# A chain of sparse layers, sparse attention and LoRA experts on one core: the main loop of the attention stage written as a loop of the engines instead of one straight line

## The chip, the core and the metric

The kernel runs on one core of a Trainium2 chip. The core has five engines that run their own instruction streams and meet at semaphores: TensorE (PE; its weight loads are shown as PEld), VectorE (DVE), ScalarE (ACT), GpSimd (POOL) and SyncE (SP), which here issues all transfers. The metric is the device time in microseconds of one execution; it is the median of three runs.

## The reference

The input x is 2 x 1024 tokens of 512 numbers. Four layers follow, each as x = x + layernorm(layer(layernorm(x))).

```python
x = x + _layernorm(_L0_attn_ref(_layernorm(x), w1, w2, b2, sparse_mask))   # masked linear layer and gelu
x = x + _layernorm(_L0_ffn_ref(_layernorm(x), gate, up, down, ...))        # 4-bit gated layer, 1376 wide, with low-rank parts
x = x + _layernorm(_L1_attn_ref(_layernorm(x), wq, wk, wv, wo))            # 32 heads of 16, 8 key heads
x = x + _layernorm(_L1_ffn_ref(_layernorm(x), A, B, Wr, br))               # 8 LoRA experts of rank 16, softmax router

# inside _L1_attn_ref
chunk_max = padded.reshape(b, N_HEADS, s, n_chunks, CHUNK).max(axis=-1)    # best score of each 16 keys
_, topk_idx = jax.lax.top_k(chunk_max, k_top)                              # 8 chunks are kept
allowed = causal & (tok_mask | init_mask | recent_mask)                    # plus the first and the last 128 keys
attn = softmax(where(allowed, scores, NEG)); out = attn @ v @ wo.T
```

## The kernel before

The program is five stages, each a block of its own: `setup_and_sparse`, `gated`, `project`, `attention` and `output_and_routed`. The change is in `attention` alone.

There the work is cut into 16 groups (2 sequences x 8 key heads; 4 query heads share one key head) of 8 tiles of 128 queries, 128 tiles in all. Two tiles make a unit. A unit passes through a pipeline that is four units deep: its queries are turned, then PE makes their scores (`score`, L1209 and L1212, into three banks) while DVE takes the best of each chunk out of them and chooses (`choose`: L1363, L1377, L1380, L1409 to L1419), then PE turns the masks (`turn_mask`, L1197), then it makes the masked scores (`masked_score`, L1222 to L1228, two banks) that ACT exponentiates (`exponent`, L1302), and weighs the values with them (`weigh`, L1241). POOL writes the masks' last parts (L1449, L1455). A block of 8 units is two groups, and is called a turn here; `body(t, u)` writes unit u of turn t, and the turns differ only in the values that semaphores are awaited for and, on SP, in addresses. `schedule` sets the order of PE's and ACT's pieces in a unit.

`over_units` calls `body` for the first four units, which fill the pipeline, and then for 8 turns of 8 units. In the kernel before both are Python loops, so each engine's program is one straight line of 68 units, and each awaited value is a constant in it. SP's loop over the turns (from L1136) is of the same kind.

Two other stages already have loops of the engines: `gated` (`over_groups`, a `Fori` of three rounds and a last round written out, L547 to L550) and `project` (L868 for PE). In these a value that depends on the round is made in a register of the engine's sequencer, which is the part that reads instructions and hands them to the engine. `Count` holds such values for DVE's waits on its own earlier work: `settle` fixes the count before a loop, `enter` makes the base of a round, and `leave` goes on behind the loop.

Of the kernel before, what the change touches and what calls it, by code (L numbers as in the profile page):

```python
# [32 lines left out]
SEQ_TILES = SEQ // P  # L33
# [7 lines left out]
GQ = HEADS // KV  # L41
# [14 lines left out]
GROUPS = BATCH * KV  # L56
# [921 lines left out]
def attention(nc, m, s, dram):  # L978
# [15 lines left out]
    CLOSES = 3  # L994
# [32 lines left out]
    dve_seq = Count(s("d_dve_seq"))  # L1027
# [43 lines left out]
    def ring_of_close(g, place):  # L1071

        last = isinstance(g, int) and g == GROUPS
        return g * RING + ((0 if last else score_at[2 * place + 1]) + place - CLOSES)
# [42 lines left out]
            places += [(f, ("turn_k", Step(t, 2 * u + 4), half)) for f, half in ((0.55, 0), (0.9, 1))]  # L1117
        return [x for _, x in sorted(places, key=lambda x: x[0])]

    def over_units(body):  # L1120


        for u in range(4):
            body(0, u)
        for t in range(GROUPS // 2):
            for u in range(4, SEQ_TILES + 4):
                body(t, u)

    with nc.Block() as block:
        @block.sync  # L1130
        def _(sp):
            def load_rows(g, p):
                sp.dma_start(staged[p].rearrange("p (v r) -> p v r", r=WIDE)[:, :, 0:ROWS],
                             dram["rows"][ds(g, 1)].squeeze(0).rearrange("p (v r) -> p v r", r=ROWS)).then_inc(staged_in[p], 16)

            def load_v(g, p):  # L1136
                sp.dma_start(v_staged[p], m.arena[:, ds(g * (SEQ_TILES * 32) + V_AT, SEQ_TILES * 32)]).then_inc(v_in[p], 16)

            def store(g, p):
                sp.wait_ge(reduced, ring_of_close(g + 1, CLOSES - 1) + 4)  # L1140
                sp.dma_start(m.arena[:, ds(g * (SEQ_TILES * GQ * HD) + O_AT, SEQ_TILES * GQ * HD)], o_staged[p]).then_inc(stored[p], 16)

            for p in range(2):
                load_rows(p, p)
                load_v(p, p)
            load_last_weights(sp, m, dram)
            for t in range(GROUPS // 2 - 1):
                for p in range(2):
                    sp.wait_ge(top_turned, t * 2 * TT + (p + 1) * TT)
                    load_rows(t * 2 + (2 + p), p)  # L1150
                    sp.wait_ge(summed, t * 2 * BK + ((p + 1) * BK + PROBS))
                    load_v(t * 2 + (2 + p), p)
                    store(t * 2 + p, p)
            for p in range(2):
                store(GROUPS - 2 + p, p)
            for p in range(2):
                sp.wait_ge(stored[p], 16 * (GROUPS // 2 + 1))

        @block.tensor
        def _(pe):  # L1160
# [115 lines left out]
            turn_k(0, 0, 0, 1, False)  # L1276
            for k in range(2):
                turn_q(Step(0, k))
            over_units(body)

        @block.scalar
        def _(act):
# [7 lines left out]
            def keep_q(st):  # L1290
                act.wait_ge(top_turned, st.g * TT + (3 + st.at))
                act.activation(query_aug[st.slot][0:WIDE, :], turn_bank[0:WIDE, 0:N], ACT.Copy).then_inc(top_kept, 1)  # L1292
# [29 lines left out]
                keep_k(0, 0, half)  # L1322
            for k in range(2):
                keep_q(Step(0, k))
            over_units(body)

        @block.vector
        def _(dve):
# [99 lines left out]
                for st in front[1:]:  # L1428
                    choose(st)

            over_units(body)

        @block.gpsimd
        def _(pool):
# [24 lines left out]
            def body(t, u):  # L1459
                for st in stages(t, u)[0]:  # L1460
                    mask_parts(st)

            over_units(body)


def load_last_weights(sp, m, dram):

    sp.dma_start(m.f32(WOT_AT, DC * D), dram["woT"]).then_inc(m.last_in, 16)
    sp.dma_start(m.f32(LOWW_AT, DC * LOW_N), dram["low_w"]).then_inc(m.last_in, 16)
    sp.dma_start(m.f32(LBT_AT, D), dram["lora_BT"]).then_inc(m.last_in, 16)  # L1470
    sp.dma_start(m.f32(BR_AT, LORA_H)[0:1, :], dram["br"].rearrange("(a h) -> a h", a=1)).then_inc(m.last_in, 16)
# [319 lines left out]
```

## Time and profile before

| | us |
|---|---|
| Median of 3 runs (lowest, highest) | 1422.83 (1420.85, 1424.94) |
| Profiled execution: its time | 1420.85 |
| Profiled execution: its span | 1419.1 |
| PE busy | 1258.2 (89%) |
| DVE busy | 963.6 (68%) |
| ACT busy | 807.4 (57%) |
| POOL busy | 345.8 (24%) |

The span runs from the first to the last instruction that the profiler saw. Busy time is that in which an engine had at least one instruction under way. The page also cuts the span into 40 slices and gives the busy share of each in tenths:

```profile
PE   8957999999999699489999999999999999977995
DVE  5885655656564344388888888888888888842653
ACT  2524633536151266357777777777777777763553
PEclk9985999999999899779999999999999999998996
```

The attention stage is the long even stretch from slice 17 to slice 36. Its 8 turns begin with the first score of a unit, and the first of them begins at 641.5 us.

### The profile page before, as it was taken

To read this page: it belongs to the slowest core of one execution; us is meant where nothing else is said; L and a number is where in the kernel's file an instruction comes from. 1 tells how busy PE (TensorE), PEld (TensorE's weight loads), DVE (VectorE), ACT (ScalarE), POOL (GpSimd) and SP (SyncE) were. 2 spreads that over 40 slices of the span, in tenths; PEclk is the share of its full clock that TensorE was granted. 3 is DMA by queue.
4 is the path that set the end of the run, shared out by engine and by line. 5 is a ranking of instruction groups with operands and counts; after the bars stand their busy time and mean duration, and the time that the engine had idled before them with its cause. 6 is when DMAs were issued, how large, how long until landed. Compare 5 with 4: busy or idle time off the path is not lost. (4 is left out here: it accounts for less than half of the span.)

```text
span 1419.1 us, 30396 instructions
## 1 busy us (share of the span) xinstructions
PE 1258.2 (89%) x10398; PEld 692.9 (49%) x10494; DVE 963.6 (68%) x3106; ACT 807.4 (57%) x1541; POOL 345.8 (24%) x877
## 2 busy tenths in 40 slices
PE   8957999999999699489999999999999999977995
PEld 3423444444444355245555555555555555544563
DVE  5885655656564344388888888888888888842653
ACT  2524633536151266357777777777777777763553
POOL 3430000000000333222222222222222223212664
PEclk9985999999999899779999999999999999998996
DMA  9401000000000044611011111101111110002221
GB/s 331 176 1 44 1 1 0 0 0 0 0 0 1 6 83 83 121 30 27 6 23 27 27 27 27 27 6 27 24 27 27 27 27 13 2 9 60 69 73 45
DMA packets 144965, 53.47 MB, mean 38 GB/s; under 512 B 133516, under 2 KB 135692, under 8 KB 144192
## 3 DMA queue, kind: packets, MB, share of 16 engines
q1 hardware_dynamic: 144832, 51.74, 16.0%
q8 instruction: 78, 1.28, 0.4%
q14 instruction: 55, 0.45, 0.1%
HBM read 29.19 MB, written 12.06 MB: 29 GB/s over the span
## 5 line engine op out<-in xcount | busy, mean ns | idle before, releaser
L1302 ACT ACTIVATE arena<-bank 128x512 f32<-128x512 f32 x576 | 337.6, 608 | 160.7 <-PE bank L1222 75.3
L1363 DVE TENSOR_REDUCE arena<-bank 128x32 f32<-128x512 f32 x528 | 338.9, 679 | 66.5 <-PE bank L1209 53.5
L1209 PE MATMUL bank<-arena 96*128 96x512 f16 (+3 forms) x832 | 226.7, 321 | 7.3 <-DVE arena L1363 3.0
L1222 PE MATMUL bank<-arena 113*128 113x512 f16 x576 | 216.7, 386 | 9.9 <-ACT arena L1302 6.2
L1241 PE MATMUL bank<-arena 128*32 128x128 f32 x4608 | 165.7, 277 | 16.0 <-ACT arena L1302 15.8
L1455 POOL TENSOR_SCALAR arena<-arena 128x128 bf16<-128x128 bf16 x384 | 143.8, 374 | 140.8 <-DVE arena L1418 119.7
L585 PE MATMUL bank<-arena 128*128 128x512 f16 (+1 forms) x704 | 170.0, 385 | 0.0
L1241 PEld LDWEIGHTS bank<-arena 128*32 128x32 f32 x4608 | 114.1, 109 | 51.2 <-ACT arena L1302 27.8
L597 PE MATMUL bank<-arena 128*128 128x512 f16 (+1 forms) x528 | 118.2, 386 | 3.1 <-ACT arena L657 3.1
L1449 POOL TENSOR_TENSOR arena<-arena 128x4 f16<-128x4 f32 x128 | 27.4, 214 | 352.8 <-DVEq L1398 333.9
L585 PEld LDWEIGHTS bank<-arena 128*128 128x128 f16 (+1 forms) x704 | 71.1, 101 | 84.5 <-issue 4.9
L1209 PEld LDWEIGHTS bank<-arena 96*128 96x128 f16 x832 | 77.0, 98 | 68.2 <-DVE arena L1363 23.5
L1212 PE MATMUL bank<-arena 128*128 128x128 bf16 x512 | 107.0, 222 | 0.0
L735 DVE SCALAR_TENSOR_TENSOR arena<-bank,arena 128x512 f32<-128x512 f32 (+1 forms) x88 | 65.5, 748 | 56.3 <-PE bank L585 55.3
L210 POOL TENSOR_TENSOR arena<-arena 128x1 f32<-128x1 f32 x32 | 7.8, 244 | 383.8 <-DVE arena L206 383.3
L666 ACT ACTIVATE arena<-bank 128x512 f32<-128x512 f32 (+1 forms) x88 | 52.5, 596 | 76.6 <-PE bank L581 76.5
L1222 PEld LDWEIGHTS bank<-arena 113*128 113x128 f16 x576 | 54.7, 97 | 76.2 <-ACT arena L1302 50.8
L597 PEld LDWEIGHTS bank<-arena 128*128 128x128 f16 (+1 forms) x528 | 52.0, 99 | 69.1 <-issue 6.6
L1292 ACT ACTIVATE arena<-bank 96x512 f16<-96x512 f32 x128 | 78.0, 609 | 10.4 <-PE bank L1169 10.4
L1296 ACT ACTIVATE arena<-bank 49x512 f16<-49x512 f32 x128 | 75.8, 592 | 6.8 <-PE bank L1197 3.6
L1377 DVE MAX8 arena<-arena 128x8 f32<-128x40 f32 (+5 forms) x384 | 75.6, 199 | 5.6 <-DVE arena L1363 0.5
L1380 DVE MATCH_REPLACE8 arena<-arena 128x40 f32<-128x40 f32 (+5 forms) x384 | 68.0, 188 | 0.0
(175 smaller groups left out, 2005.0 us busy)
## 6 DMA issues: line engine op xcount, KB each, us to landing
arena<-arena SPq DMA_DIRECT2D x32, 256.0 KB, 2.9
arena<-qk_rows SPq DMA_DIRECT2D x16, 480.0 KB, 5.9
qk_rows<-arena SPq DMA_DIRECT2D x16, 384.0 KB, 3.6
arena<-in_x SPq DMA_DIRECT2D x4, 1024.0 KB, 12.4
out<-arena SPq DMA_DIRECT2D x16, 256.0 KB, 2.1
arena<-in_down_qT SPq DMA_DIRECT2D x1, 2816.0 KB, 25.9
arena<-in_up_qT SPq DMA_DIRECT2D x1, 2752.0 KB, 18.4
arena<-in_gate_qT SPq DMA_DIRECT2D x1, 2752.0 KB, 31.3
```

What stands on the lines that cost most here:

```text
L585: last = pe.matmul(m.banks[k][0:r, :], W[k][:, dc * INNER + i * P:dc * INNER + i * P + r], part[:, dc * G * P:(dc + 1) * G * P], start=par ...
L597: last = pe.matmul(m.banks[6 + t % 2][:, :], left[0:r, t * P:(t + 1) * P], right[0:r, :], start=i == 0 and n == 0, stop=i == IT - 1 and n ...
L1209: last = pe.matmul(bank[:, at:at + k1 - k0], query_aug[st.slot][0:WIDE, h * P:(h + 1) * P], key_aug[st.p][0:WIDE, k0:k1], start=True, stop ...
L1212: last = pe.matmul(bank[:, at + k1 - k0 - P:at + k1 - k0], m.ident_bf, m.causal, start=False, stop=True)
L1222: last = pe.matmul(bank[:, :], key_aug[st.p][0:KROWS, j * P:(j + 1) * P], query_aug[st.slot][0:KROWS, :], start=True, stop=not extra)
L1241: last = pe.matmul(sums[st.k % 2][32 * h:32 * h + 32, :], v_staged[st.p][:, j * 32:(j + 1) * 32], probs[u % PROBS][:, h * P:(h + 1) * P], ...
L1292: act.activation(query_aug[st.slot][0:WIDE, :], turn_bank[0:WIDE, 0:N], ACT.Copy).then_inc(top_kept, 1)
L1296: act.activation(query_aug[st.slot][MASK_AT:KROWS, :], turn_bank[MASK_AT:KROWS, 0:N], ACT.Copy).then_inc(mask_kept, 1)
L1302: act.activation(probs[u % PROBS], back_bank[u % 2][:, :], ACT.Exp, scale=float(HD) ** -0.5).then_inc(probs_ready, 1)
L1363: dve.tensor_reduce(out=cm[:, number * per:(number + 1) * per], in_=score_bank[bank_of_score(front, number)][:, :].rearrange("p (c d) -> p ...
L1377: dve_seq.mark(dve.max(out=tp[:, h * TOPK:(h + 1) * TOPK], in_=chunks(cm, h)))
L1455: last = pool.tensor_scalar(out=chunk_diag[st.slot][:, h * P:(h + 1) * P], in0=m.ident_bf, scalar1=own_dropped[p4][:, h:h + 1], scalar2=NE ...
```

## The change

`over_units` now takes the engine. It writes the first four units as before, then one `Fori` of that engine with 7 rounds whose body is a turn, and then the last turn written out. DVE's own counter is carried through the loop by `settle`, `enter` (with the number of marks in a turn) and `leave`. SP's loop over the turns becomes a `Fori` too. No operation on data is added or removed, and their order is the same on each engine. Line numbers above 1117 move by up to 8.

```diff
--- before.py
+++ after.py
@@ -1117,14 +1117,22 @@
             places += [(f, ("turn_k", Step(t, 2 * u + 4), half)) for f, half in ((0.55, 0), (0.9, 1))]
         return [x for _, x in sorted(places, key=lambda x: x[0])]
 
-    def over_units(body):
+    def over_units(eng, body, seq=None, per=0):
 
 
         for u in range(4):
             body(0, u)
-        for t in range(GROUPS // 2):
+        if seq:
+            seq.settle()
+        with eng.Fori(0, GROUPS // 2 - 1) as t:
+            if seq:
+                seq.enter(t, per)
             for u in range(4, SEQ_TILES + 4):
                 body(t, u)
+        if seq:
+            seq.leave(GROUPS // 2 - 1)
+        for u in range(4, SEQ_TILES + 4):
+            body(GROUPS // 2 - 1, u)
 
     with nc.Block() as block:
         @block.sync
@@ -1144,7 +1152,7 @@
                 load_rows(p, p)
                 load_v(p, p)
             load_last_weights(sp, m, dram)
-            for t in range(GROUPS // 2 - 1):
+            with sp.Fori(0, GROUPS // 2 - 1) as t:
                 for p in range(2):
                     sp.wait_ge(top_turned, t * 2 * TT + (p + 1) * TT)
                     load_rows(t * 2 + (2 + p), p)
@@ -1276,7 +1284,7 @@
             turn_k(0, 0, 0, 1, False)
             for k in range(2):
                 turn_q(Step(0, k))
-            over_units(body)
+            over_units(pe, body)
 
         @block.scalar
         def _(act):
@@ -1322,7 +1330,7 @@
                 keep_k(0, 0, half)
             for k in range(2):
                 keep_q(Step(0, k))
-            over_units(body)
+            over_units(act, body)
 
         @block.vector
         def _(dve):
@@ -1428,7 +1436,7 @@
                 for st in front[1:]:
                     choose(st)
 
-            over_units(body)
+            over_units(dve, body, dve_seq, 2 * CLOSES + 2 * (SEQ_TILES - 2) * (2 * GQ + 1))
 
         @block.gpsimd
         def _(pool):
@@ -1460,7 +1468,7 @@
                 for st in stages(t, u)[0]:
                     mask_parts(st)
 
-            over_units(body)
+            over_units(pool, body)
 
 
 def load_last_weights(sp, m, dram):
```
What stands in an engine's program does change. The first place is PE's program in the middle of a turn. Before: a masked score that waits for ACT (`d_probs`), a score that waits for DVE (`d_reduced`), the turning of a mask and the weighing of three tiles.

```order
L1222 MATMUL bank3<-arena 128x512 [waits d_probs]
L1209 MATMUL bank0<-arena 128x512 [waits d_reduced]
L1197 MATMUL bank5<-arena 113x128 [waits d_minus,d_mask,d_top_kept,d_mask_kept]
L1197 MATMUL bank5<-arena 113x128 x3
L1241 MATMUL bank6<-arena 32x128 [waits d_ot,d_probs]
L1241 MATMUL bank6<-arena 32x128 x11
```
Now the same pieces (their lines are L1230, L1217, L1205 and L1249 now):

```order
L1228 REGISTER_ALU
L1230 MATMUL bank3<-arena 128x512 [waits d_probs]
L1213 REGISTER_ALU
L1217 MATMUL bank0<-arena 128x512 [waits d_reduced]
L1198 REGISTER_ALU [waits d_mask_kept]
L1201 REGISTER_ALU [waits d_top_kept]
L1205 MATMUL bank5<-arena 113x128 [waits d_mask,d_minus]
L1205 MATMUL bank5<-arena 113x128 x3
L1249 MATMUL bank6<-arena 32x128 [waits d_ot,d_probs]
L1249 MATMUL bank6<-arena 32x128 x11
```
Each awaited value is made by a REGISTER_ALU ahead of its user. A wait named beside a REGISTER_ALU is carried by the sequencer there. In a turn PE's program has 716 matmuls in both kernels; before it has 100 instructions that the sequencer handles alone (waits), and now 260 (194 REGISTER_ALU, 13 of the kind ISA, which sets several registers, and 53 waits), and one branch. For DVE it is 98 before and 219 now, for ACT 72 and 185, for POOL 12 and 41.

The second place is where one turn ends and the next begins on PE. Before, the weighing of a tile is followed by the next turn's first scores.

```order
L1241 MATMUL bank7<-arena 32x128 [waits d_probs]
L1241 MATMUL bank7<-arena 32x128 x11
L1209 MATMUL bank0<-arena 128x512 [waits d_reduced,d_top_kept]
L1209 MATMUL bank1<-arena 128x512 [waits d_reduced]
L1212 MATMUL bank1<-arena 128x128
L1222 MATMUL bank3<-arena 128x512 [waits d_probs,d_mask_kept]
```
Now the loop's counter and its branch stand there; L1127 is the line of `Fori`. The branch leads back to the loop's first instruction 6 times, and the seventh time the program goes on.

```order
L1241 REGISTER_ALU
L1249 MATMUL bank7<-arena 32x128 [waits d_probs]
L1249 MATMUL bank7<-arena 32x128 x11
L1127 REGISTER_ALU
L1127 COMPARE_AND_BRANCH
```
The third place is DVE's program where `choose` ends and the next tile's first reduction begins. Before: L1409 finds the chosen chunks among the tile's own, L1413 writes masks, L1418 adds up, and the last two rows belong to the next tile.

```order
L1409 SCALAR_TENSOR_TENSOR arena<-arena 128x32 [waits d_dve_seq]
L1413 TENSOR_SCALAR arena<-arena 128x4x24
L1418 TENSOR_REDUCE arena<-arena 128x4 [waits d_minus,d_dve_seq]
L1419 SCALAR_TENSOR_TENSOR arena<-arena 128x4x8
L1363 TENSOR_REDUCE arena<-bank0 128x32 [waits d_scored,d_minus]
L1363 TENSOR_REDUCE arena<-bank1 128x32 [waits d_scored]
```
Now the same (L1417, L1421, L1426, L1427 and L1371):

```order
L1417 SCALAR_TENSOR_TENSOR arena<-arena 128x32 [waits d_dve_seq]
L1421 TENSOR_SCALAR arena<-arena 128x4x24
L111 REGISTER_ALU
L1425 REGISTER_ALU [waits d_dve_seq]
L1426 TENSOR_REDUCE arena<-arena 128x4 [waits d_minus]
L1427 SCALAR_TENSOR_TENSOR arena<-arena 128x4x8
L1370 REGISTER_ALU [waits d_minus]
L1371 TENSOR_REDUCE arena<-bank0 128x32 [waits d_scored]
L1371 TENSOR_REDUCE arena<-bank1 128x32 [waits d_scored]
```
The wait of the small reduction for DVE's own earlier work (`d_dve_seq`) has gone from the reduction to the REGISTER_ALU ahead of it.

## Rows read from the trace of the kernel before

**Rows 1.** Windows, two of the eight turns: busy us of each engine (instructions), PEclk, DMA.
```profile
core 0: us, PE busy (x) PEld busy (x) DVE busy (x) ACT busy (x) POOL busy (x), PEclk, DMA share, GB/s
...
806.10:888.20 82.10, 76.49 (x996) 46.60 (x1004) 69.85 (x284) 60.81 (x124) 21.40 (x64) 1.00 0.15 24
...
1135.00:1217.10 82.10, 76.49 (x996) 46.61 (x1004) 69.86 (x284) 60.81 (x124) 21.40 (x64) 1.00 0.10 18
```
**Rows 2.** Waits within one turn (806.1:888.2): who waited <- for whom, total, times, longest.
```profile
ACT arena L1302 <- PE bank L1222: 9.3, 10, 1.2
PEld bank L1222 <- ACT arena L1302: 5.9, 24, 0.4
DVE arena L1363 <- PE bank L1209: 5.7, 8, 1.7
...
PEld bank L1209 <- DVE arena L1363: 2.2, 12, 0.2
PEld bank L1241 <- issue: 2.1, 6, 0.4
PEld bank L1182 <- issue: 2.1, 2, 1.0
PEld bank L1197 <- issue: 1.9, 6, 0.4
...
PEld bank L1209 <- issue: 1.6, 8, 0.2
PEld bank L1222 <- issue: 1.6, 8, 0.2
```
**Rows 3.** Sequencer instructions of the loop in `gated` (L548): ns min/median/max, first to last start.
```profile
L548 PEldq ALU_OP  x3: 32/32/32, 221.5 to 386.0; - x3
L548 PEldq COMPARE_BRANCH  x3: 76/213/231, 221.6 to 386.1; - x3
...
L548 DVEq COMPARE_BRANCH  x3: 50/63/67, 230.3 to 394.8; - x3
```
**Rows 4.** Timeline of DVE, end of the first round of `gated` (start us, us).
```profile
230.19 0.17 DVE L230 COPY arena<-arena 128x2 f32 x1 [0.16 <-DVE arena L228]
230.83 1.41 DVE L735 SCALAR_TENSOR_TENSOR arena<-bank,arena 128x512 f32<-128x512 f32 x2 [0.46 <-issue]
```
**Rows 5.** Timeline of DVE, from the last looped round of `gated` to the written-out one.
```profile
394.72 0.17 DVE L230 COPY arena<-arena 128x2 f32 x1 [0.16 <-DVE arena L228]
394.99 1.41 DVE L735 SCALAR_TENSOR_TENSOR arena<-bank,arena 128x512 f32<-128x512 f32 x2
```
**Rows 6.** DMA of 214:400, two rounds of the loop in `gated`, all queues.
```profile
DMA packets 0, 0.00 MB, mean 0 GB/s; under 512 B 0, under 2 KB 0, under 8 KB 0
```
**Rows 7.** DMA queues of one turn (806.1:888.2): packets, MB, share of 16 engines.
```profile
q8 instruction: 9, 0.15, 0.8%
q14 instruction: 5, 0.04, 0.2%
```
**Rows 8.** DMA issues: KB each, median us to landing.
```profile
arena<-arena SPq DMA_DIRECT2D x16, 128.0 KB, 2.0
```
**Rows 9.** Timeline of PE where one turn ends and the next begins (888.2).
```profile
887.44 0.86 PE L1241 MATMUL bank<-arena 128*32 128x128 f32 x24 [0.46 <-ACT arena L1302]
888.23 0.61 PE L1209 MATMUL bank<-arena 96*128 96x512 f16 x2
```
**Rows 10.** Timeline of DVE, the end of `choose` for one tile.
```profile
804.04 0.56 DVE L1377 MAX8 arena<-arena 128x8 f32<-128x24 f32 x3
804.74 0.09 DVE L1380 MATCH_VALUE_LOAD arena<-arena 128x8 f32 x1
...
805.28 0.17 DVE L1380 MATCH_REPLACE8 arena<-arena 128x24 f32<-128x24 f32 x1
805.48 0.19 DVE L1409 SCALAR_TENSOR_TENSOR arena<-arena 128x32 f32<-128x32 f32 x1
```
**Rows 11.** Windows in `gated`: a round, two pauses of PE and what follows each (columns as rows 1).
```profile
225.30:308.40 83.10, 78.83 (x355) 35.67 (x354) 49.42 (x88) 36.89 (x60) 2.94 (x8) 0.98 0.00 0
...
229.60:231.60 2.00, 0.00 (x0) 0.00 (x0) 1.23 (x5) 0.00 (x0) 0.00 (x0) 1.00 0.00 0
232.50:236.00 3.50, 3.50 (x10) 1.28 (x9) 1.38 (x2) 1.58 (x4) 0.00 (x0) 0.51 0.00 0
...
312.70:314.70 2.00, 0.00 (x0) 0.00 (x0) 1.26 (x5) 0.00 (x1) 0.00 (x0) 1.00 0.00 0
314.70:318.00 3.30, 3.27 (x16) 1.48 (x17) 2.08 (x3) 2.64 (x5) 0.00 (x0) 1.00 0.00 0
```
**Rows 12.** Waits of SP's queue within one turn (806.1:888.2).
```profile
SPq L1137 <- PE bank L1241: 65.2, 2, 32.6
```
## The prediction, written before the changed kernel had run

> **What bounds the kernel now.** I read the 40 slices first: from slice 17 to 36 PE stands at 9 and nothing else does. Then the windows, cut at the first score of each turn. The turns repeat almost exactly: 82.1 and 82.3 us, with PE busy 76.5, DVE 69.9, ACT 60.8 and POOL 21.4, at full clock [rows 1]. The reader should see that PE has 5.6 us without a matmul in a turn and that DVE is next with 12. Then the waits of one turn: ACT and DVE wait for PE in long pieces, PE for them in short ones, 5.9 us in 24 pieces for ACT's exponentials and 2.2 us in 12 for DVE's reductions on the weight loads' side [rows 2]. So PE sets the pace and the others are fed by it. Last the gaps named issue in the same view, where PE's loads waited for nothing that the profile shows: 6, 2, 6, 8 and 8 of them, 30 in a turn, 9.3 us together on the loads' side, most of it under a matmul that still runs [rows 2]. These are the places where the sequencer is late, and the change gives the sequencer more to do.
>
> **What the change takes away.** No operation on data, and no transfer. The instruction code that ACT, POOL and SP stream in falls, but all of the other engines' code is 5 blocks in a turn, 0.2% of the DMA engines [rows 7]. I find nothing to gain there: 0.
>
> **What it adds inside a turn.** PE's sequencer goes from 100 instructions of its own to 260 in a turn. What one costs is not its recorded 32 ns [rows 3] but the time until the next can follow. In rows 2 the gap ahead of L1222, with one wait instruction ahead of most of them, is 1.6/8 = 0.20 us, that ahead of L1197, with two, 1.9/6 = 0.32. I take 0.11 us for each. 160 more are 17.6 us of the sequencer in a turn of 82, so it is not full. They cost time only where the sequencer has no lead over the array.
> - Of the added instructions 111 stand ahead of a single score or masked score, most of which are 512 columns wide. In a run of those the array takes longer over a matmul than the sequencer over one such instruction, so they are covered. If the cover is gone, right behind a wait that ended late, the next load starts up to 0.11 later.
> - Upper bound: each of the 30 issue gaps [rows 2] grows by 0.1: 3.0 us in a turn. Lower bound: 0, since nothing is removed. I take 0.8, near the lower end, because the weight loads' gaps of 9.3 us [rows 2] exceed even the whole 5.6 us in which PE has no matmul [rows 1], so most of a lengthened gap still lies under a matmul.
> - DVE: 138 register instructions, mostly ahead of a reduction or a maximum, run while the previous 0.68 us reduction runs. The exposed ones are those where a wait moved from an instruction to the sequencer: the small reduction L1418, 12 times a turn. A wait on the sequencer costs 0.74 - 0.60 = 0.14 us from the end of the MAX8 run (804.04 + 0.56) to the next instruction; one on the instruction itself 805.48 - 805.45 = 0.03 [rows 10]. So 12 x 0.11 = 1.3 us a turn at most. DVE has 12 idle in a turn and 5.7 of it waiting for PE's scores [rows 1, 2], so nearly all is absorbed: bounds 0 and 1.3, taken 0.2.
> - ACT and POOL: their register instructions lie under exponentials and under waits for PE and DVE: 0; if ACT's were open they would lengthen the 24 pieces of rows 2, which the upper bound above is wide enough for.
> - SP: its loop waits for PE 65.2 of 82 us [rows 12], so slower issue is covered: 0.
>
> Sum: 1.0 us a turn in 7 turns: 7.0 us (bounds 0 and 30).
>
> **What it adds between turns.** 6 times each engine jumps back. Two cases.
> - The code is still there. The loop in `gated` shows it: between 214 and 400 us, with the jumps at 221.6 and near 305, no packet of any queue moves [rows 6], and PE's branch takes 0.21 us [rows 3]. On DVE the jump costs 0.64 us from COPY to the next operation [rows 4] against 0.27 where the loop is left [rows 5], 0.37 us more. So 0.4 us a jump, hidden or not.
> - The code has to be fetched. A turn pulls in 9 blocks of 0.15/9 = 16 KB [rows 7] for some 2100 loads, matmuls and waits [rows 1], so a block holds about 235 instructions. The new body is 2008 + 261, 9 to 10 blocks. The `gated` round is 354 loads and 355 matmuls [rows 11], about 3 blocks, and that is the largest body that the trace shows to stay. I take it that 9 or 10 blocks do not stay (three in four). A fetch is then: 0.8% x 16 x 82.1 / 9 = 1.17 us of transfer [rows 7], plus what a small transfer needs at the least. 128 KB from on-chip memory land in 2.0 us [rows 8]; 8 KB for each of 16 engines take 0.6 of it at the same rate, which leaves 1.4. Estimate: 2.6 us.
>
> The Trainium skill has this as a rule (Runtime: NRT & Kernel Launch, Instruction fetch mechanics): PE's instruction memory holds 2048 instructions and the other engines' 512, it is filled in order, and a "taken branch whose target isn't in the current 2-page window forces a DMA fetch". Taken literally the 3 blocks of the `gated` loop would be fetched again too, and the trace shows none [rows 6], so the window is not two pages on PE; by the page's size for PE a body of 2269 is too large and the jump costs a fetch, as in the second case, 15 us in all.
>
> So a jump on PE: 0.4 for the branch and the first register instructions, 2.6 for the fetch, less the lead. The lead is at most the run of L1241 that ends the turn, 0.86 us [rows 9]; I take 0.5. 2.5 us each. DVE jumps at about the same moment and is idle there anyway, ACT too: 0, and up to 1 each if their fetch ends later than PE's. 6 x 2.5 = 15.0 us. Bounds: 6 x 0 (all under the last burst) and 6 x 4 = 24.
>
> A pause of PE can also cost clock. In `gated` a 2.0 us pause is followed by 3.5 us at a granted 0.51, which is the 1.2 GHz level, and another of the same length by none at all [rows 11]. One lowered stretch costs 3.5 x 0.5 = 1.7 us; over 6 pauses 0 to 10 us, taken 1.
>
> **The sum.** 7.0 + 15.0 + 1.0 = 23.0 us, two thirds of it in the jumps. On the profiled execution, 1420.85 us (span 1419.1 and 1.75 around it), this gives 1443.9. That execution lies 2.0 below the median of the runs, 1422.83, so the median should be 1445.8, forecast 1446.
>
> **The rivals.**
> - The body stays resident. For: the `gated` loop does [rows 6], and where the code stays the jump is 0.4 at most. Against: three times as many blocks. 7.0 + 6 x 0.3 = 9: 1432.
> - The sequencer is the bound. For: 30 issue gaps in a turn, and 0.11 us for each added instruction. Against: they lie under matmuls. Then 3.0 to 4.3 us a turn with DVE's, 7 x 3.6 = 25, plus 16 for the jumps: 1464.
> - Faster than before: the issue gaps are in part late instruction blocks, and a loop whose code stays removes them. For: 9 blocks in a turn come in while PE works [rows 7], and the gaps have no releaser. It decides if code stays and if the gaps follow the blocks. Against: 30 gaps for 9 blocks, and turns alike to 0.2 us. The gain is at most what is left of PE's 5.6 us after ACT's share, about 1.5 us in 6 turns: -9, and with half of the register cost 1418.
> - The change leaves the pace as it is, because PE's lead covers jumps and register work alike: within 4 us, 1423 to 1427.
>
> **How the numbers follow.** Forecast (a fetch at each jump, register work mostly covered) 0.50; resident 0.17; sequencer the bound 0.20; no change 0.08; faster 0.05. The likeliest case alone spans 1437 to 1456. The range goes from 1428, which takes in the resident case, to 1468, which takes in most of the sequencer's; what is left out is the last two cases and the tail above. A difference counts from 0.3%, 4.3 us, about what a measurement of this kernel can tell. Faster 0.05, within it 0.08, slower 0.87.
>
> **What would show it.** In the windows of the changed kernel the seven looped turns should be 83.3 us plus a jump, the written-out last one as before. At each of the 6 jumps the timeline of PE should show one pause of 2 to 3 us, named issue, and the instruction queue one block just inside it; 9 to 10 blocks in every turn. If pauses are under 0.5 and the queue is silent in the loop, the code stayed and the forecast is too high. If the pauses are as said and a turn between them is 85 us or more, with many more or longer gaps named issue on PE's loads, the register work was not covered. If the slices of PEclk fall inside the stage, the clock term was too small. A shorter turn would refute the whole.

## The result, and the profile after

| | us |
|---|---|
| Before, median of 4 runs (lowest, highest) | 1421.84 (1419.50, 1424.94) |
| After, median of 4 runs (lowest, highest) | 1458.94 (1456.79, 1461.99) |
| Ratio, 95% interval | 1.0261 (1.0231 to 1.0291) |
| Profiled execution after: time, span | 1461.08, 1459.3 |

The loops cost 37.1 us. The forecast was 1446 with a range of 1428 to 1468: the sign and the range held, the size came out at 37 instead of 23. The span that the prediction gave to its likeliest case alone, 1437 to 1456, did not hold the result.

First the page of the profile of the changed kernel: the slices of PE and of its granted clock, the two instruction queues, and the group of the scores (L1217 now, L1209 before).

```profile
PE   8957999999998798499899898998989989987995
...
PEclk9985999999999899589999999999999999998996
...
q8 instruction: 95, 1.56, 0.4%
q14 instruction: 92, 0.75, 0.2%
...
L1217 PE MATMUL bank<-arena 96*128 96x512 f16 (+3 forms) x832 | 233.7, 330 | 28.0 <-issue 19.4
```

The same lines of before:

```profile
q8 instruction: 78, 1.28, 0.4%
q14 instruction: 55, 0.45, 0.1%
...
L1209 PE MATMUL bank<-arena 96*128 96x512 f16 (+3 forms) x832 | 226.7, 321 | 7.3 <-DVE arena L1363 3.0
```

PE's row of tenths, even at 9 before, now has an 8 wherever a slice holds a border between turns. The scores had 7.3 us of idle time ahead of them and have 28.0 now, 19.4 of it named issue. More instruction code is fetched: 17 packets more on q8, 37 more on q14. The clock row still reads 9 all through the stage, and it misleads: the execution's mean granted clock fell from 0.950 to 0.936. Windows cut at the first score of each turn show where (columns as [rows 1]):

```profile
730.46:817.76 87.30, 78.21 (x992) 48.15 (x1005) 70.41 (x284) 61.03 (x124) 21.33 (x64) 0.98 0.14 23
817.76:906.98 89.22, 79.25 (x992) 48.95 (x1004) 70.62 (x284) 61.15 (x124) 21.36 (x64) 0.96 0.14 23
...
996.34:1085.41 89.07, 79.55 (x992) 48.91 (x1004) 70.62 (x284) 61.24 (x124) 21.34 (x64) 0.96 0.14 23
```

A turn takes 87.3 us or some 89 instead of the 82.1 to 82.3 of [rows 1]. PE does the same work but is busy 1.7 to 3.1 us longer, nearly all of it by the lower clock (in the first looped turn, at full clock, it is busy 0.3 us longer). DVE, ACT and POOL are busy within 0.8 us of before.

The timeline of PE at one border, beside [rows 9] (start us, us, then the idle time ahead of it in brackets):

```profile
817.77 0.60 PE L1217 MATMUL bank<-arena 96*128 96x512 f16 x2 [3.23 <-issue]
```

Two views of the same jump: the branch on PE's sequencer, and the queues between the branch and the first new instruction, 813.9 to 815.5 and 815.5 to 817.7:

```profile
L1127 PEldq COMPARE_BRANCH  x1: 3616/3616/3616, 813.9 to 813.9; - x1
...
q8 instruction: 1, 0.02, 4.3%
q14 instruction: 2, 0.02, 3.3%
...
q14 instruction: 2, 0.02, 2.7%
```

The branch that took 0.21 us in `gated` [rows 3] takes 3.62 us here. One block for PE passes in the first 1.6 us of it (4.3% of 16 engines x 1.6 us = 1.10 us on one engine), and after that nothing moves on q8. What fills the other 2.5 us of the branch the trace does not show.

The clock behind two jumps, in windows of 3.3 to 3.4 us:

```profile
730.60:733.90 3.30, 3.30 (x13) 1.58 (x13) 1.61 (x3) 1.82 (x5) 0.00 (x0) 0.50 0.03 7
...
819.30:822.70 3.40, 2.41 (x11) 1.32 (x11) 3.15 (x7) 2.25 (x6) 0.00 (x0) 0.50 0.01 2
822.70:826.10 3.40, 3.40 (x34) 2.03 (x32) 1.71 (x5) 1.90 (x4) 0.00 (x0) 0.50 0.01 2
826.10:829.50 3.40, 3.34 (x43) 2.09 (x43) 2.27 (x14) 1.85 (x4) 0.22 (x1) 1.00 0.02 5
```

After the first jump the array runs at 0.50, which is the 1.2 GHz level, for one such stretch, after the second for two. The turn behind the short one takes 87.3 us, that behind the long one 89.2. Behind the six jumps it is one stretch twice and two stretches four times.

Last, the first looped turn, which no jump precedes, from its first score to its last weighing, before and after, and the issue gaps ahead of the turned masks in it (1.9 us in 6 before, as in [rows 2]):

```profile
641.49:723.05 81.56, 75.91 (x972) 46.00 (x980) 69.31 (x281) 60.24 (x124) 21.39 (x64) 1.00 0.15 24
...
644.08:726.26 82.18, 76.19 (x972) 47.00 (x980) 69.79 (x281) 60.26 (x124) 21.34 (x64) 1.00 0.14 24
...
PEld bank L1205 <- issue: 2.9, 8, 0.5
```

At full clock and with no jump behind it the looped turn takes 0.6 us more. This is the register work: the gaps in which PE's sequencer is late have grown, from 1.9 us in 6 to 2.9 us in 8 ahead of the turned masks.

**The bill.** The profiled execution of the change is 40.2 us longer than that of before. Of these 2.6 lie ahead of the turns (the first score comes at 644.08 us instead of 641.49); over the profiled executions of all the kernels here that moment lies anywhere from 640.67 to 646.14 us, so it is no cost of the loops. The other 37.6 us lie between the first score and the last weighing of the seventh turn:

- Pauses, 19.8 us. From the start of a turn's last weighing to the next turn's first score there are 3.98 to 4.20 us at the six jumps, 0.80 before. The page's row has 19.4.
- Register work, 5.2 us. Inside, the seven turns of before take 81.34 to 81.56 us each. A looped turn at full clock takes 82.18, as above and in experiment 4. Seven times 82.18 are 5.2 us more than those seven together.
- Clock, 12.6 us. This is what the inside of the seven looped turns takes over 82.18: 1.0 in the two turns in which the clock stood low for 3.4 us, 2.8 to 3.1 in three of the four with 6.8 us, and 1.7 in the last, whose low stretch had begun in the pause. This part differs between executions: counted in the same way it is 7 us in experiment 1 and 8 us in experiment 9.

The Trainium skill (TensorE: Matmul & The Clock Gate, HAM oscillation) prices a throttled stretch at its time times 1 - 1.2/2.4, so at half. By that an estimate for the 34 us of low clock in these turns is 17 us. The turns show 12.6: a part of the low stretches falls into pauses and into other time in which the array waits.

### The profile page after: what moved, and what is told of

Same layout as the page of the kernel before. It is cut to its first block and busy times, and to the rows that moved or that the text cites. A ratio compares the mean times of both kernels' runs of the same rounds, so it can differ in the third digit from the quotient of the medians.

```text
span 1459.3 us, 33504 instructions
## 1 busy us (share of the span) xinstructions
PE 1277.0 (88%) x10398; PEld 707.8 (49%) x10494; DVE 967.9 (66%) x3106; ACT 809.2 (55%) x1541; POOL 345.1 (24%) x877
## 5 line engine op out<-in xcount | busy, mean ns | idle before, releaser
L1371 DVE TENSOR_REDUCE arena<-bank 128x32 f32<-128x512 f32 x528 | 339.3, 679 | 96.7 <-PE bank L1217 63.2
L1217 PE MATMUL bank<-arena 96*128 96x512 f16 (+3 forms) x832 | 233.7, 330 | 28.0 <-issue 19.4
L1230 PE MATMUL bank<-arena 113*128 113x512 f16 x576 | 222.0, 395 | 9.6 <-ACT arena L1310 6.2
L1249 PE MATMUL bank<-arena 128*32 128x128 f32 x4608 | 167.2, 279 | 16.0 <-ACT arena L1310 15.8
L1249 PEld LDWEIGHTS bank<-arena 128*32 128x32 f32 x4608 | 115.3, 110 | 51.6 <-ACT arena L1310 28.8
L1217 PEld LDWEIGHTS bank<-arena 96*128 96x128 f16 x832 | 78.2, 99 | 88.4 <-issue 34.0
L1230 PEld LDWEIGHTS bank<-arena 113*128 113x128 f16 x576 | 55.8, 99 | 75.6 <-ACT arena L1310 37.6
```

What stands on the lines that cost most here:

```text
L1217: last = pe.matmul(bank[:, at:at + k1 - k0], query_aug[st.slot][0:WIDE, h * P:(h + 1) * P], key_aug[st.p][0:WIDE, k0:k1], start=True, stop ...
L1230: last = pe.matmul(bank[:, :], key_aug[st.p][0:KROWS, j * P:(j + 1) * P], query_aug[st.slot][0:KROWS, :], start=True, stop=not extra)
L1249: last = pe.matmul(sums[st.k % 2][32 * h:32 * h + 32, :], v_staged[st.p][:, j * 32:(j + 1) * 32], probs[u % PROBS][:, h * P:(h + 1) * P], ...
L1371: dve.tensor_reduce(out=cm[:, number * per:(number + 1) * per], in_=score_bank[bank_of_score(front, number)][:, :].rearrange("p (c d) -> p ...
```

## The experiments

My theory after the result was that PE's fetch and the clock that falls after it make the whole loss. The rivals were that the register work pays, that VectorE's or ScalarE's jumps pay, and that the fetch could have been hidden.

**1. Only PE loops.** The other engines run their turns written out, by a second function that unrolls as before; SP too.

```diff
-            over_units(act, body)
+            over_units_straight(act, body)
```
(the same for `dve` and `pool`)

> Only PE's turns are a loop; ACT, DVE, POOL and SP keep their straight line with constants. Theory A (PE's six jumps, each with a fetch of code of some 3.6 us and a stretch of lowered clock behind it, make the loss): the whole of it stays, +35 to +38 us over the kernel before. Theory B (register instructions of all engines, or the jumps of ACT and DVE, carry a share): clearly less, +15 to +28.

Measured: 1455.89 us, ratio 1.0237 (1.0208 to 1.0265); 33.6 us over the kernel before, which was 1422.31 in this set of runs. One turn and the page's row of the scores:

```profile
819.19:906.40 87.21, 78.27 (x993) 48.67 (x1006) 70.19 (x284) 61.03 (x124) 21.21 (x64) 0.98 0.14 23
...
L1225 PE MATMUL bank<-arena 96*128 96x512 f16 (+3 forms) x832 | 232.0, 327 | 26.9 <-issue 18.6
```

PE's loop alone makes nine tenths of the loss, with the same pauses (18.6 us) and a lowered clock behind each, here for 3.4 us five times and for 6.8 us once; by the bill's way of counting the clock is 7 us of this profiled execution. That is 1.4 us under the window of A, and above that of B. The first looped turn, ahead of any jump, takes 82.25 us inside, 0.7 more than before, so PE's register work is in it too. What it does not tell is whether the others' loops are free, or only hidden behind PE's.

**2. All loop but PE.**

```diff
-            over_units(pe, body)
+            over_units_straight(pe, body)
```

> All engines but PE loop; PE keeps its straight line. Theory A: no difference from the kernel before, within 3 us, though DVE and ACT jump and may fetch. Theory B: +8 to +20 us.

Measured: 1462.18 us, ratio 1.0280 (1.0251 to 1.0308); 39.9 us over before, more than the whole change. Both theories fell, and mine by most: the loops that I had costed at nothing cost as much by themselves. The timeline of DVE at a border, DVE's branch and its next two sequencer instructions in that stretch (L1127, L1378), the page's row of the scores, and a turn:

```profile
815.11 0.18 DVE L1435 SCALAR_TENSOR_TENSOR arena<-arena 128x32 f16<-128x32 f32 x1
820.48 1.89 DVE L1379 TENSOR_REDUCE arena<-bank 128x32 f32<-128x512 f32 x3 [5.20 <-issue]
...
L1127 DVEq COMPARE_BRANCH  x1: 72/72/72, 815.1 to 815.1; - x1
...
L1127 DVEq FUSED_REGOPS  x1: 63/63/63, 818.0 to 818.0; - x1
...
L1378 DVEq FUSED_REGOPS  x1: 69/69/69, 820.4 to 820.4; - x1
...
L1225 PE MATMUL bank<-arena 96*128 96x512 f16 (+3 forms) x832 | 233.3, 329 | 32.9 <-DVE arena L1379 29.1
...
815.29:903.90 88.61, 78.72 (x996) 47.91 (x1004) 70.56 (x284) 61.13 (x124) 21.38 (x64) 0.96 0.13 23
```

DVE's record of the branch is short (72 ns), and the wait stands behind it: the loop's first instruction comes 2.9 us after the branch, the second 2.4 us later still. PE, whose scores need DVE's reductions out of the way, waits 29.1 us for them in all. Two stops in a row look like two blocks fetched one after the other. In the first looped turn, ahead of any jump, PE needs the 81.56 us of before: the register work of DVE, ACT and POOL costs nothing there. q14's packets are of 8 KB (92 packets, 0.75 MB), half of q8's.

**3. Seven loops of one round.** PE, DVE, ACT and POOL never jump backwards; SP keeps its loop. The expectation takes it that every register instruction of the change is there.

```diff
-        with eng.Fori(0, GROUPS // 2 - 1) as t:
+        for r in range(GROUPS // 2 - 1):
+            with eng.Fori(r, r + 1) as t:
```

> Seven loops of one round each take the place of the one loop of seven on ACT, DVE, POOL and PE, so that every register instruction of the changed kernel is there and no engine jumps back. Theory A: the kernel before within 3 us (0 to 0.4 us a turn). Theory B, the register work: 7 times 1 to 5 us, +7 to +35 us.

Measured: 1422.05 us, ratio 1.0002 (0.9987 to 1.0017). PE's seven branches take 0.07 us each, since none is taken. A turn, and what PE's sequencer does for the scores in a turn of the change and then in a turn here:

```profile
805.00:887.30 82.30, 76.69 (x996) 46.76 (x1007) 70.06 (x285) 60.80 (x124) 21.23 (x64) 1.00 0.14 24
...
L1213 PEldq ALU_OP  x68: 32/32/36, 817.8 to 900.1; - x68
...
L1213 PEldq EVENT_SEMAPHORE  x16: 51/51/51, 806.2 to 881.8; - x16
```

The turn is that of [rows 1], and so is the code: with one round the awaited values are constants again. In a turn PE's sequencer handles 1 register instruction of the kind ALU_OP and 100 waits, where the change has 194 and 53; the whole execution has 30595 records, before 30396, the change 33504. So this run has neither the jumps nor the register work of these four engines. It shows that the two together make the loss, and does not tell them apart. What tells them apart are turns with the register work and no jump ahead: the first of the change and of experiment 1, the second of each pair in experiment 4, and all of experiment 6.

**4. A body of two turns.** Three rounds, so two jumps, and the last two turns written out.

```diff
-        with eng.Fori(0, GROUPS // 2 - 1) as t:
+        with eng.Fori(0, (GROUPS // 2 - 1) // 2) as r:
```

> The loop's body is two turns, three rounds, and the last two turns are written out: two jumps in place of six, the same register work a turn in six turns. Theory A: 2 x (3.9 + 1.7 to 3.4) = +11 to +15 us. Theory B: the register work of six turns stays and only jumps go: +25 us or more.

Measured: 1437.74 us, ratio 1.0111 (1.0082 to 1.0141): 15.4 us over before for two jumps. A second turn of a pair, with no jump ahead of it (inside, from its first score to its last weighing):

```profile
723.69:805.87 82.18, 76.19 (x972) 47.01 (x980) 69.86 (x281) 60.26 (x124) 21.36 (x64) 1.00 0.14 24
```

That is the first turn of the change again, and the three others without a jump ahead take 82.18 to 82.19 us. The branches took 3.49 and 3.51 us, and behind the first the clock stayed down longer than behind any jump of the change:

```profile
808.70:818.90 10.20, 8.70 (x52) 4.58 (x53) 4.86 (x10) 4.87 (x10) 0.00 (x0) 0.50 0.02 6
```

Six looped turns of register work at some 0.7 us are 4.2 us. This leaves 5.6 us for each jump here, against (19.8 + 12.6)/6 = 5.4 us in the change by the bill. The rest of the loss follows the number of jumps taken.

**5. A shorter body on PE.** Does the code stay if the body is shorter? The weighing takes constants in place of its operands; first written out, then with PE's loop alone. What is left out is said in the expectation.

```diff
-                        last = pe.matmul(sums[st.k % 2][32 * h:32 * h + 32, :], v_staged[st.p][:, j * 32:(j + 1) * 32],
-                                         probs[u % PROBS][:, h * P:(h + 1) * P], start=j == 0, stop=j == st.i, tile_position=(0, 32 * h))
+                        last = pe.matmul(sums[st.k % 2][32 * h:32 * h + 32, :], ones32,
+                                         m.ident4[:, h * P:(h + 1) * P], start=j == 0, stop=j == st.i, tile_position=(0, 32 * h))
```

> All turns written out as before the change. The only edit: the weighing multiplies take constants of one 16-bit type on both sides in place of the values and the float32 probabilities, so each is one pass and two instructions instead of four; the output is then not the attention's. This run is the reference for the short body with a loop. Both theories expect less work on TensorE and a time below the kernel before, by up to about 100 us if the weighing's passes stand on the path; neither theory puts a number on it.

> The same constants in the weighing, and TensorE alone loops. Its body is 1693 instructions instead of 2269 (6.6 blocks of 256 instead of 8.9). Theory A (the instruction memory of TensorE holds some number of blocks between 3, which the short loop of the gated stage shows to stay, and 8.9, which is fetched anew each turn; a body that fits costs no fetch): the branch at each jump is followed by the next instruction within 0.5 us, queue q8 carries no packet between the second and the last turn, and the run is within 3 us of the straight reference. Theory B (a jump backwards over more than a few blocks throws everything away whatever the body's length): pauses of 3.4 to 3.8 us at each of six jumps, q8 busy at each, 20 to 40 us over the straight reference.

Measured: written out 1364.24 us, looped 1413.89, 49.7 more. Theory A of residency fell. The looped run, its branch and one border:

```profile
L1128 PEldq COMPARE_BRANCH  x7: 83/3476/3857, 716.6 to 1216.8; - x7
...
804.03 0.60 PE L1226 MATMUL bank<-arena 96*128 96x512 f16 x2 [3.38 <-issue]
```

A body of two thirds is fetched anew as well: 79 packets on q8 against 60 in its reference. The largest body seen to stay is still the 3 blocks of `gated` [rows 6]. The pauses are as long as before: from the last weighing to the first score 3.7 to 4.4 us, against 0.28 in the reference, 22.3 us more in all. Another 27.5 us are inside the turns. The first of these, ahead of any jump, is only 0.3 us longer; behind each jump the clock stands low for 6.8 or 10.2 us. The loss is 10 us above theory B's window.

**6. Work for the array during the fetch.** Six more float32 multiplies at the end of each of the first seven turns, whose result nobody reads: written out, then with PE's loop alone, then with all loops of the change.

```diff
+            def filled(t, u):
+                body(t, u)
+                if u == SEQ_TILES + 3 and not (isinstance(t, int) and t == GROUPS // 2 - 1):
+                    for _ in range(6):
+                        pe.matmul(m.banks[6][:, P:4 * P], m.ident, m.f32(CONST_AT, 3 * P), start=True, stop=True)
```

> All turns written out as before the change, with six more float32 multiplies of 128x384 at the end of each of the first seven turns on TensorE, whose results nobody reads. Reference for the next run. Each set keeps the array busy for about 3.8 us, so both theories expect 20 to 27 us over the kernel before, less what of it falls into time in which TensorE waited anyway.

> The same six extra multiplies at the end of each turn, and TensorE alone loops, so that the branch is met by the sequencer while the array still has work queued. Theory A (the pause of the fetch begins when the sequencer meets the branch, and the sequencer runs only as far ahead of the array as a short queue lets it, a microsecond or less): the array still stands for some 2.5 to 3.4 us at each jump, the clock is halved after each, and the run is 25 to 38 us over its straight reference, as without the extra multiplies. Theory B (the sequencer runs ahead by all of the extra work, so that the fetch is hidden under it and the clock is held): within 5 us of its straight reference.

> The whole change with the six extra multiplies at the end of each of the first seven turns on TensorE: all engines loop. Reference is the straight run with the same multiplies (1450.0 us); with TensorE's loop alone it was 1454.2. The extra multiplies give the array 4.1 us of queued work while the engines fetch. Theory A (each engine's fetch begins at its own branch and costs the path only what lasts beyond the queued work): VectorE's first reduction, 5.3 us after its branch, is late by 1 to 2 us, the clock is not halved, and the run is 5 to 18 us over its reference. Theory B (the fetches of VectorE and ScalarE hold back work that the array needs later in the turn, whatever it has queued at the border): 30 to 45 us over its reference.

Measured: 1449.99, 1454.17 and 1457.33 us. With this work in place PE's loop costs 4.2 us instead of 33.6, and all loops 7.3 instead of 37.1 (the third run's own before was 1424.10). PE's branch of the second run and its timeline at one jump, and then a turn of the first and of the second:

```profile
L1127 PEldq COMPARE_BRANCH  x1: 3892/3892/3892, 811.9 to 811.9; - x1
...
812.16 4.14 PE L1294 MATMUL bank<-arena 128*128 128x384 f32 x12
816.13 0.60 PE L1225 MATMUL bank<-arena 96*128 96x512 f16 x2
```
```profile
817.86:903.98 86.12, 81.37 (x1017) 48.88 (x1016) 69.91 (x284) 60.80 (x124) 21.22 (x64) 1.00 0.14 23
```
```profile
816.13:903.10 86.97, 81.94 (x1018) 50.04 (x1018) 70.02 (x284) 60.81 (x124) 21.22 (x64) 1.00 0.15 23
```

The fetch is no shorter, the branch takes 3.89 us here. But the sequencer met it at 811.9, before the array had begun the six multiplies, so all of them were queued ahead of it, and the array goes from them to the next turn's scores without a gap. The clock stays at 1.00. So the sequencer gets 4 us of work ahead of the array when nothing makes it wait; in the change it reaches the branch with nothing queued but the weighing that had just been released [rows 9]. Some 0.85 us a turn remain (86.12 against 86.97). They lie inside the turn: from the last weighing to the next first score both runs take 4.77 us at every border, while from the first score to the last weighing it is 82.15 to 82.33 us with the loop and 81.36 to 81.57 without. So PE's jump costs nothing here, and what is left of its loop is the register work, 5 us over seven turns in the profiled executions. In the third run PE waits 0.44 us for DVE at the same place, where it stood 4.4 us in experiment 2; the rest is covered too.

This is no way to win time: the six multiplies cost 25.3 us by themselves over the kernel before (1424.74 in this set of runs).

**7. One instruction more ahead of DVE's loop.** Experiment 2 with a semaphore instruction more (the two calls leave one record more in the trace, 32377 against 32376), so that the loop's first instruction is no longer the last of an 8 KB block.

```diff
+            for _ in range(2):
+                dve.sem_inc(m.turnstile, 1)
             over_units(dve, body, dve_seq, 2 * CLOSES + 2 * (SEQ_TILES - 2) * (2 * GQ + 1))
```

> As the run with every loop but TensorE's (1462.2 us), with one instruction more on VectorE ahead of its loop, which moves the loop's first instruction from the last place of one 8 KB block of code to the first place of the next. Theory A (VectorE's first reduction comes 5.3 us after its branch because two blocks are fetched one after the other, 2.8 and 2.35 us; TensorE waits for that reduction): the second fetch is gone, the first reduction comes about 3 us after the branch, and the run is 6 x 2.35 = 14 us shorter, more if the array's clock falls for less time after a shorter pause: 1438 to 1448 us. Theory B (the 5.3 us are the cost of VectorE's jump wherever its code lies, or ScalarE's fetch of 2.5 us sets the delay alone): within 4 us of 1462.

Measured: 1443.72 us, ratio 1.0139 (1.0122 to 1.0156), 18.5 us less than without it (20 by the two ratios, since the kernel before ran at 1424.10 in this set). DVE's border, its two sequencer instructions, PE's border, the page's row, and one turn (2.2 us of PE's pause is the border's, 15.8 the run's):

```profile
808.72 0.18 DVE L1435 SCALAR_TENSOR_TENSOR arena<-arena 128x32 f16<-128x32 f32 x1
811.88 1.29 DVE L1379 TENSOR_REDUCE arena<-bank 128x32 f32<-128x512 f32 x2 [2.97 <-issue]
...
L1127 DVEq FUSED_REGOPS  x1: 62/62/62, 811.6 to 811.6; - x1
L1378 DVEq FUSED_REGOPS  x1: 69/69/69, 811.8 to 811.8; - x1
...
812.62 0.61 PE L1225 MATMUL bank<-arena 96*128 96x512 f16 x1 [2.18 <-DVE arena L1379]
...
L1225 PE MATMUL bank<-arena 96*128 96x512 f16 (+3 forms) x832 | 230.9, 326 | 19.9 <-DVE arena L1379 15.8
...
895.93:981.50 85.57, 78.01 (x996) 47.49 (x1004) 70.49 (x285) 61.09 (x124) 21.40 (x64) 0.98 0.14 23
```

The second stop is gone: the two instructions follow each other within 0.2 us, where they were 2.4 apart, and PE waits 15.8 us for DVE instead of 29.1. The instruction queue q14 carries 86 packets instead of 92, one fewer for each jump, as it should if a jump fetches one block fewer. I put the remaining 5.2 us of the gain down to the clock (a turn at 0.98 instead of 0.96). So the place of a loop's start in the blocks of code was worth 18.5 us here.

**8. ACT, POOL and SP loop.** PE and DVE straight.

> ScalarE, GpSimd and SyncE loop; TensorE and VectorE run their turns written out. ScalarE fetches anew at each of six jumps (2.4 to 2.7 us in the run with every loop but TensorE's). Theory A (that fetch delays TensorE by itself, since TensorE waits for ScalarE's casts and exponentials at the border of two turns, and the array's clock falls after the pause): 6 x 2 to 2.6 us of delay and 0 to 20 us by the clock, 12 to 35 us over the kernel before. Theory B (VectorE's jump made the whole delay and ScalarE's lies beside it or is caught up within a unit): within 6 us of the kernel before.

Measured: 1425.68 us, ratio 1.0018 (1.0006 to 1.0031), 1.6 us over before. ACT at a border and one turn:

```profile
813.08 0.60 ACT L1318 ACTIVATE arena<-bank 128x512 f32<-128x512 f32 x1 [1.98 <-PE bank L1238]
...
811.32:894.30 82.98, 76.75 (x996) 46.52 (x1004) 70.05 (x284) 60.80 (x124) 21.22 (x64) 1.00 0.14 24
```

ACT is back 2.4 to 2.8 us after its branch, and the row's 1.98 is what it stood idle, and PE, which runs a few scores ahead, stands for 0.6. The clock holds. The profiled execution, the longest of ten at 1429.44 us, shows more than the medians: it is 4.5 us longer than before from the first score of the first turn to that of the last, 0.5 to 0.9 for each jump. All but 2 to 5 of experiment 2's 40 us therefore came with DVE's loop. SP and POOL cost no more than that; the packets of q14 are 73 here against 55, and 18 more for six jumps are ACT's blocks: its body (124 operations and 185 of the sequencer, 2.4 blocks) does not stay, while POOL, with a body of 105 instructions, resumed 0.2 us after its branch (branch at 815.5, next at 815.7 in experiment 2).

The Trainium skill (Runtime: NRT & Kernel Launch, Instruction fetch mechanics) says that a "taken branch whose target isn't in the current 2-page window forces a DMA fetch of the target page before execution can continue". ACT, DVE and both bodies on PE behave so, and POOL's short body stays. The loop of `gated` on PE, about 3 blocks, was not fetched again [rows 6], so there two pages are not the limit. The same section of the Trainium skill gives 16 KB for every engine's block; here PE's packets have that size (q8), and q14's have 8 KB.

**9. The whole change, with experiment 7's instruction.**

> The whole change, with the one instruction more on VectorE ahead of its loop that moves the loop's start to the next block of code. Theory A (at each jump the engines fetch side by side and the border costs the longest of the pauses, not their sum: with the padding VectorE is back after about 3 us, before TensorE after 3.5 to 4 us, so that TensorE's own fetch sets the delay): the time of TensorE's loop alone, 1453 to 1458 us, and the periods of that run, about 87.3 us. Theory B (the pauses add, or TensorE's pause alone was not what the whole change pays for): 1463 us or more by a sum, or the 1444 us of the padded run with TensorE straight if TensorE's pause is hidden.

Measured: 1458.69 us, 38.8 over its own before (1419.92), ratio 1.0263 (1.0238 to 1.0288): nothing gained over the change (1.0261), and not measurably above PE's loop alone (1.0237, 1.0208 to 1.0265). The median is 0.7 us above A's window; the 1444 of B is refuted, and so is a sum of the two loops (33.6 + 19.6 us over before).

```profile
819.04 0.60 PE L1217 MATMUL bank<-arena 96*128 96x512 f16 x2 [3.30 <-issue]
...
819.47 1.29 DVE L1371 TENSOR_REDUCE arena<-bank 128x32 f32<-128x512 f32 x2 [3.80 <-PE bank L1217]
```

The engines fetch side by side. DVE now waits for PE's scores, so its own fetch lies under PE's, and the border costs the longest pause.

| loops | over before, us | PE's pause at a border | PEclk in a turn |
|---|---|---|---|
| all (the change) | 37.1 | 3.2, issue | 0.96 to 0.98 |
| PE | 33.6 | 3.4, issue | 0.98 |
| all but PE | 39.9 | 4.4, DVE | 0.96 |
| all but PE, DVE's start moved | 19.6 | 2.2, DVE | 0.98 |
| ACT, POOL, SP | 1.6 | 0.6, ACT | 1.00 |
| all, seven loops of one round: no jump and no register work (SP loops) | -0.3 | none | 1.00 |

## Why the prediction came out as it did

- **What bounds the kernel** held. PE sets the pace, and everything that cost time did so by making PE stand or by slowing it.
- **Register work: 7.0 us forecast, 5.2 measured.** The mechanism held: the issue gaps on PE's loads grew, from 9.6 to 11.5 us in the first turn, and two thirds of the growth stayed under matmuls. Of the 0.8 us a turn for PE 0.6 to 0.8 were there. The 0.2 for DVE were not: in experiments 2, 7 and 8 the first looped turn takes PE 81.56 to 81.58 us, as before the change. Experiment 3 does not bear on this, as the register work is not in it. The rival of the sequencer as the bound, at 1464 near to what was measured, is refuted: its 25 us of register work are 5.
- **The code is fetched at each jump**: held. The reading that the 3 blocks of `gated` stay and 9 or 10 do not is right, and experiment 5 narrows it to somewhere between 3 and 6.6 blocks.
- **Jumps: 15.0 us forecast, 19.8 measured.** The transfer was right, 1.17 forecast and 1.10 measured. What was undersized is what lies around it: 1.4 us taken from an ordinary transfer [rows 8], where the fetch of 3.62 us leaves 2.5. The 0.4 for branch and first instructions and the lead of 0.5 are together right to 0.3: 3.62 of branch end in 3.23 of pause.
- **DVE's and ACT's jumps: 0 forecast.** In the sum this came out right, and the reason given, that DVE is idle there anyway, did not. DVE's way back takes 5.4 us, not "up to 1" more than PE's, and alone it costs more than PE's jump. It added little only because PE stood at the same time (experiments 1, 2 and 9).
- **Clock: 1.0 us forecast, bound 10, measured 12.6 (7 and 8 in experiments 1 and 9).** This is the miss that matters. The rows of `gated` showed two pauses of 2.0 us, one followed by a lowered clock and one not [rows 11], and I took the price of one stretch (1.7 us) times less than one in six. All six pauses were followed by one, and four of them by two stretches of 3.4 us at 0.50. The bound itself assumed a single stretch for each pause. A pause of over 3 us was not among the rows, so the shorter pauses were no price for it, and its stretch could be of any length. The prediction had also named turns of 85 us between the pauses as a sign of uncovered register work; three turns take 84.9 to 85.3 us inside, and it is the clock.

Together: 23.0 - 1.8 + 4.8 + 11.6 = 37.6, the length that the turns gained, against 37.1 by the medians. That the range held is in part luck: its upper end was set to take in the sequencer as the bound, which did not come true, and the likeliest case alone ended at 1456. The tell-tale that I named for the clock, a fall in the page's slices, was a bad one: a slice of 36 us hides 3.4 us at half speed. The windows of the turns show it.

## What to carry to other kernels

A backward jump over a body longer than what the engine keeps costs a pause on the engine that sets the pace, and on TensorE a third to two thirds as much again in clock after it. Count taken jumps first: one cost 4.3 to 5.4 us here (experiment 1 and the change). The register instructions of a whole turn, 160 more on TensorE's sequencer, cost 0.6 to 0.8 us; they remain where the jump is hidden, and it takes turns without a jump ahead to see them. When an experiment is to leave one part of a change in place, look in its trace whether the part is there (experiment 3). Before rolling up a loop, look for a place where the array has several microseconds of queued work with no wait in it and put the border there; if none exists, make the body several turns long. And when one engine's jump has been hidden, look at the next: here VectorE's jump was worse than TensorE's, and one instruction ahead of its loop was worth 18.5 us once TensorE's was out of the way.

## What the hardware showed that I had not expected

- A branch back to code that is fetched anew takes 3.3 to 4.0 us on PE (the change and experiments 1, 4, 5, 6 and 9), of which 1.1 is the transfer of 16 KB. On DVE the first instruction is back 2.8 to 3.3 us after the branch and on ACT 2.4 to 3.1, with 8 KB blocks; if the target is the last instruction of its block, DVE pays another 2.4 us for the block behind it, as the shift by one instruction in experiment 7 indicates.
- The branch's 3.9 us are fully hidden when the array has 4.1 us of multiplies queued (experiment 6).
- A standing array of 2.2 us (experiment 7) is followed by the 1.2 GHz level, one of 0.6 us (experiment 8) is not; of two of 2.0 us in `gated` one was [rows 11].
- 160 more sequencer instructions in a turn on PE cost 0.6 to 0.8 us, through issue gaps that grow; 121 more on DVE cost nothing (the first looped turns of the change and of experiments 1, 2, 7 and 8).
